# Keys of both batch pairs from unsplit weights, a third raw weight buffer, and scores of batch 0 ahead of the keys

### What does this kernel compute?

```python
x = x + tanh(g_xattn[0]) * attention0(layernorm(x), ctx, ctx)      # 8 heads of 32, no weights
x = x + tanh(g_ffn[0])   * relu_ffn(layernorm(x))
x = x + tanh(g_xattn[1]) * attention1(layernorm(x), ctx)           # 16 heads of 64
x = x + tanh(g_ffn[1])   * experts(layernorm(x))                   # 32 routed and 2 shared

# in attention1
q = (xn @ w_q).reshape(B, SQ, 16, 64)
kv = context @ w_kv                                                # keys and values
k, v = split(kv, 2)
scores = einsum('bqhd,bhkd->bhqk', q * SCALE, k)
```

### What does the change do?

The key units of both pairs multiply the key weights as loaded with the context as loaded, in float32. The split of the key weights, its eight subtractions and four roundings, goes away, with the buffers of the two parts. A third raw buffer takes the query weights, so that their load waits for nothing; the load of the output weights waits for the split of the values. The first loads stand in another order, and on TensorE the transposes of batches 0 and 1 and both scores of batch 0 stand ahead of the first key unit. The lists of VectorE, ScalarE and GpSimd are reordered too, and some steps of the second attention and of the router on TensorE.

```diff
+    BUFFER = (0, 1, 2, 1)
...
-        self.raw = sb("attn_w_raw", [P, 2, self.CHUNK])
+        self.allocate_chunks((self.VALUE,), sb)
+        self.raw = sb("attn_w_raw", [P, 3, self.CHUNK])
...
-        self.await_split(sp, c - 2)
-        if c == 2:
-            sp.wait_ge(self.projection_ready, QUARTERS)
-        sp.dma_start(self.raw[:, c % 2, :], self.k.a["attn_w"][c - 2]).then_inc(self.loaded[c % 2], 16)
+        if c == self.OUT:
+            self.await_split(sp, self.VALUE)
+        sp.dma_start(self.raw[:, self.BUFFER[c], :], self.k.a["attn_w"][c - 2]).then_inc(self.loaded[c % 2], 16)
...
-        if kind == "K" and p == 0:
-            for b in range(2):
+        if kind == "K":
+            for b in (2 * p, 2 * p + 1):
                 pe.wait_ge(k.ctxT_loaded[b], 16)
...
-                                    k.ctxT(0)[:, kk], start=kk == 0, stop=kk == K2 - 1)
+                                    k.ctxT(p)[:, kk], start=kk == 0, stop=kk == K2 - 1)
...
         def _(sp):
-            k.load_piece(sp, 'b1')
             k.load_piece(sp, 'x0')
             k.load_piece(sp, 'ctxT0')
+            k.load_piece(sp, 'b1')
+            k.load_piece(sp, 'x23')
             w.load_keys(sp, 0)
-            k.load_piece(sp, 'x23')
             w.load_keys(sp, 1)
+            w.load_keys(sp, 2)
...
         def _(dve):
+            norm0.moments(dve, 0)
             k.set_ones(dve)
-            norm0.moments(dve, 0)
             norm0.apply(dve, 0)
             norm0.moments(dve, 1)
+            norm0.apply(dve, 1)
             a0.queries(dve, 0)
-            norm0.apply(dve, 1)
...
         def _(act):
+            a0.mask_keys(act, 0)
+            a0.mask_keys(act, 1)
             w.context_high(act, 0)
-            a0.mask_keys(act, 0)
-            w.high(act, 0, 0)
-            a0.mask_keys(act, 1)
...
         def _(pe):
             k.warm_up(pe, 7)
             a0.transposed(pe, 0)
+            k.warm_up(pe, 2)
+            a0.transposed(pe, 1)
             k.warm_up(pe, 1)
+            a0.scores(pe, 0, 0)
+            a0.scores(pe, 0, 1)
             proj.fill(pe, 0)
-            a0.scores(pe, 0, 0)
-            a0.transposed(pe, 1)
-            a0.scores(pe, 0, 1)
-            proj.fill(pe, 1)
             a0.transposed(pe, 2)
             a0.transposed(pe, 3)
+            proj.fill(pe, 1)
             a0.scores(pe, 1, 0)
```

More of the change, by code:

```diff
@@ L226, in allocate_early @@
     def allocate_early(self, sb):
-        self.allocate_chunks((self.KEY, self.VALUE), sb)
-        self.raw = sb("attn_w_raw", [P, 2, self.CHUNK])
+        self.allocate_chunks((self.VALUE,), sb)
+        self.raw = sb("attn_w_raw", [P, 3, self.CHUNK])
     def load(self, sp, c):
-        self.await_split(sp, c - 2)
-        if c == 2:
-            sp.wait_ge(self.projection_ready, QUARTERS)
-        sp.dma_start(self.raw[:, c % 2, :], self.k.a["attn_w"][c - 2]).then_inc(self.loaded[c % 2], 16)
+        if c == self.OUT:
+            self.await_split(sp, self.VALUE)
+        sp.dma_start(self.raw[:, self.BUFFER[c], :], self.k.a["attn_w"][c - 2]).then_inc(self.loaded[c % 2], 16)
     def load_keys(self, sp, q):
@@ L250, in high @@
         at = self.quarter(q)
-        if c < 2:
-            act.wait_ge(self.key_loaded[q] if c == self.KEY else self.half_loaded[c][q // 2], 16)
+        if c == self.VALUE:
+            act.wait_ge(self.half_loaded[c][q // 2], 16)
         else:
             act.wait_ge(self.loaded[c % 2], 16)
-        act.activation(self.h[c][:, at], self.raw[:, c % 2, at], ACT.Copy).then_inc(self.high_done[c], 1)
+        act.activation(self.h[c][:, at], self.raw[:, self.BUFFER[c], at], ACT.Copy).then_inc(self.high_done[c], 1)
     def low(self, pool, c, i):
@@ L261, in low @@
         pool.wait_ge(self.high_done[c], i // 2 + 1)
-        pool.tensor_tensor(self.l[c][:, at], self.raw[:, c % 2, at], self.h[c][:, at].bitcast(F32), ALU.subtract)\
+        pool.tensor_tensor(self.l[c][:, at], self.raw[:, self.BUFFER[c], at], self.h[c][:, at].bitcast(F32), ALU.subtract)\
             .then_inc(self.low_done[c], 1)
@@ L335, in fill @@
                     ins = pe.matmul(bank[:, j * 2 * P:(j + 1) * 2 * P], raw[:, kk, j * P:j * P + P],
-                                    k.ctxT(0)[:, kk], start=kk == 0, stop=kk == K2 - 1)
+                                    k.ctxT(p)[:, kk], start=kk == 0, stop=kk == K2 - 1)
             ins.then_inc(self.ready, 1)
             return
[L339 to L347, removed]
+        w.await_split(pe, {"V": w.VALUE, "Q": w.QUERY}[kind])
+        if kind == "Q":
+            pe.wait_ge(self.x_low, p + 1)
+            wh, wl = w.part(w.QUERY)
             for j in range(2):
@@ L351, in fill @@
                     ins = three_passes(pe, bank[:, j * 2 * P:(j + 1) * 2 * P], wh[:, n, kk, cols], wl[:, n, kk, cols],
-                                       moving[0][:, kk, :], moving[1][:, kk, :], kk == 0, kk == K2 - 1)
+                                       self.xh[:, kk, :], self.xl[:, kk, :], kk == 0, kk == K2 - 1)
         else:
@@ L1303, in _ @@
         def _(sp):
-            k.load_piece(sp, 'b1')
             k.load_piece(sp, 'x0')
             k.load_piece(sp, 'ctxT0')
+            k.load_piece(sp, 'b1')
+            k.load_piece(sp, 'x23')
             w.load_keys(sp, 0)
-            k.load_piece(sp, 'x23')
             w.load_keys(sp, 1)
+            w.load_keys(sp, 2)
             k.load_piece(sp, 'ctxT23')
+            w.load_half(sp, 1, 0)
+            w.load_half(sp, 1, 1)
             k.load_context(sp, 0)
-            w.load_half(sp, 1, 0)
-            w.load_keys(sp, 2)
+            k.load_more_constants(sp)
+            w.load_keys(sp, 3)
             k.load_context(sp, 1)
-            w.load_half(sp, 1, 1)
-            w.load_keys(sp, 3)
-            k.load_more_constants(sp)
+            w.load(sp, 2)
             w.load(sp, 3)
-            w.load(sp, 2)
-            ex.load(sp, 2)
             ex.load(sp, 1)
             ex.load(sp, 0)
+            ex.load(sp, 2)
             ex.load(sp, 3)
@@ L1334, in _ @@
             norm0.inverse_deviation(pool, 1)
-            w.low(pool, 0, 0)
             norm0.inverse_deviation(pool, 2)
@@ L1338, in _ @@
             a0.mask_keys_pool(pool, 2)
+            a0.mask_keys_pool(pool, 3)
+            w.low(pool, 1, 0)
             w.context_low(pool, 0)
-            w.low(pool, 1, 0)
             w.low(pool, 1, 1)
             w.low(pool, 1, 2)
-            a0.mask_keys_pool(pool, 3)
             w.low(pool, 1, 3)
@@ L1347, in _ @@
             w.low(pool, 1, 6)
+            k.gate_biases(pool)
             w.low(pool, 1, 7)
-            k.gate_biases(pool)
-            w.low(pool, 0, 1)
             norm1.inverse_deviation(pool, 0)
[L1352 to L1355, removed]
+            ffn.hidden_biases(pool)
+            ffn.add_bias(pool, 0)
             norm1.inverse_deviation(pool, 1)
-            w.low(pool, 0, 6)
-            w.low(pool, 0, 7)
@@ L1359, in _ @@
[L1359 to L1364, removed]
             ffn.add_bias(pool, 1)
             w.low(pool, 2, 0)
+            w.low(pool, 2, 1)
+            w.low(pool, 3, 0)
+            w.low(pool, 3, 1)
+            w.low(pool, 3, 2)
+            w.low(pool, 2, 2)
             ffn.add_bias(pool, 2)
-            w.low(pool, 3, 2)
+            w.low(pool, 2, 3)
@@ L1369, in _ @@
+            norm1.inverse_deviation(pool, 2)
             norm1.inverse_deviation(pool, 3)
-            w.low(pool, 2, 1)
-            w.low(pool, 2, 2)
-            w.low(pool, 2, 3)
+            w.low(pool, 3, 3)
             w.low(pool, 2, 4)
+            w.low(pool, 3, 4)
+            w.context_low(pool, 1)
             w.low(pool, 2, 5)
             w.low(pool, 2, 6)
-            w.low(pool, 3, 3)
+            w.low(pool, 3, 5)
             norm2.inverse_deviation(pool, 0)
-            w.low(pool, 3, 4)
@@ L1379, in _ @@
-            w.low(pool, 3, 5)
-            w.low(pool, 2, 7)
-            a1.add_bias(pool, 0)
             w.low(pool, 3, 6)
             ffn.add_bias(pool, 3)
+            a1.add_bias(pool, 0)
+            w.low(pool, 2, 7)
+            norm2.inverse_deviation(pool, 1)
             w.low(pool, 3, 7)
-            norm2.inverse_deviation(pool, 1)
             ex.weights_low_third(pool, 0, 0)
             ex.weights_low_third(pool, 0, 1)
-            a1.add_bias(pool, 1)
-            ex.weights_low_third(pool, 0, 2)
@@ L1390, in _ @@
-            a1.add_bias(pool, 2)
             norm3.inverse_deviation(pool, 0)
             router.low(pool, 0)
+            a1.add_bias(pool, 1)
+            a1.add_bias(pool, 2)
+            a1.add_bias(pool, 3)
+            ex.weights_low_third(pool, 0, 2)
+            norm3.inverse_deviation(pool, 1)
             ex.weights_low_third(pool, 1, 0)
             ex.weights_low_third(pool, 1, 1)
-            norm3.inverse_deviation(pool, 1)
-            a1.add_bias(pool, 3)
             ex.weights_low_third(pool, 1, 2)
+            norm3.inverse_deviation(pool, 2)
@@ L1398, in _ @@
```

(133 more changed lines are left out.)

### What did one profiled run look like?

The page is one execution under the profiler, slowest core; times in us unless marked ns, Lnnn a source line. Parts: engine busy times, 40 slices in busy tenths (PEclk is TensorE's granted clock), DMA queues, the critical chain, the costliest instruction groups (busy, mean ns, idle before and its releaser), DMA issues.

```text
span 255.2 us, 4865 instructions; the slowest of 8 cores (252.8 to 255.2 us)
## 1 busy us (share of the span) xinstructions
PE 243.4 (95%) x1696; PEld 210.1 (82%) x1696; DVE 179.7 (70%) x385; ACT 146.9 (58%) x391; POOL 123.4 (48%) x140
## 2 busy tenths in 40 slices
PE   8599999899899999999999999999999999999994
PEld 6367769679797888998888888988898888888893
DVE  1495769875779998459784767677676868676776
ACT  3489898673899997262474535353535445353422
POOL 1479688781031131736789653534445353535202
PEclk9999999999999999999999999999999999999999
DMA  5971331000502000220334334242323333230002
GB/s 133 294 256 22 146 123 46 0 3 0 186 3 64 0 4 1 64 62 17 109 90 150 88 106 121 68 123 68 121 68 117 92 95 118 68 124 2 0 3 82
DMA packets 7799, 20.66 MB, mean 81 GB/s; under 512 B 864, under 2 KB 1632, under 8 KB 7520
## 3 DMA queue, kind: packets, MB, share of 16 engines
q1 hardware_dynamic: 7488, 20.09, 25.4%
q10 hardware_dynamic: 288, 0.26, 0.3%
HBM read 19.83 MB, written 0.52 MB: 80 GB/s over the span
## 4 chain that ended last, share of the span: by engine, by line
PE 85%; DVE 7%; DMA 3%; issue 1%; ACT 1%; DVEq 0%; SPq 0%; ACTq 0%
PE banks L68 23%; PE banks L70 22%; PE banks L69 22%; DMA attn_w_raw<-in_attn_keys 3%; PE banks L753 3%; PE banks L772 3%; PE banks L738 3%; PE banks L335 2%; PE banks L462 2%; PE banks L478 1%; DVE x_normed L201 1%; PE banks L488 1%; DVE f_g L674 1%; DVE block L1198 1%; PE banks L895 1%
## 5 line engine op out<-in xcount | busy, mean ns | idle before, releaser
L1157 POOL TENSOR_TENSOR w_low<-w_raw,w_high 128x768 fp32r<-128x768 f32 x29 | 53.7, 1853 | 52.0 <-ACT w_high L1120 52.0
L1135 ACT ACTIVATE gu_high<-gu 128x512 fp32r<-128x512 f32 (+1 forms) x35 | 21.5, 618 | 68.9 <-PE banks L70 63.3
L1198 DVE SCALAR_TENSOR_TENSOR block<-banks,combine,block 128x256 f32<-128x256 f32 x130 | 54.0, 478 | 1.7 <-PE banks L70 1.7
L70 PE MATMUL banks<-hT_low,w_high 128*128 128x512 f32 (+1 forms) x144 | 54.9, 381 | 0.0
L69 PE MATMUL banks<-hT_high,w_low 128*128 128x512 f32 (+1 forms) x144 | 54.7, 380 | 0.0
L68 PE MATMUL banks<-hT_high,w_high 128*128 128x512 f32 (+1 forms) x144 | 54.4, 378 | 0.1
L1167 DVE TENSOR_TENSOR gu<-silu,banks 128x512 f32<-128x512 f32 x34 | 23.4, 687 | 37.1 <-ACT silu L1127 37.0
L68 PE MATMUL banks<-w_high,gu_high 128*128 128x256 f32 x136 | 38.1, 280 | 0.5 <-DVE block L1198 0.5
L69 PE MATMUL banks<-w_high,gu_low 128*128 128x256 f32 x136 | 37.8, 278 | 0.0
L70 PE MATMUL banks<-w_low,gu_high 128*128 128x256 f32 x136 | 37.8, 278 | 0.0
L70 PEld LDWEIGHTS banks<-hT_low,w_high 128*128 128x128 f32 x144 | 27.1, 188 | 4.8
(11 more groups left out here) (154 smaller groups left out, 476.9 us busy)
## 6 DMA issues: line engine op xcount, KB each, us to landing
w_raw<-in_experts SPq DMA_DIRECT2D x34, 384.0 KB, 3.1
attn_w_raw<-in_attn_w SPq DMA_DIRECT2D x2, 1024.0 KB, 5.0
attn_w_raw<-in_attn_keys SPq DMA_DIRECT2D x4, 256.0 KB, 9.0
attn_w_raw<-in_attn_values SPq DMA_DIRECT2D x2, 512.0 KB, 10.3
constants_b<-in_pack_b SPq DMA_DIRECT2D x1, 607.0 KB, 11.3
ctx<-in_ctx SPq DMA_DIRECT2D x2, 256.0 KB, 9.4
block<-in_piece_b SPq DMA_DIRECT2D x1, 256.0 KB, 3.4
block<-in_piece_x SPq DMA_DIRECT2D x1, 256.0 KB, 8.1
```

What stands on the lines that cost most here:

```text
L70: return pe.matmul(out, ah, bl, start=False, stop=last)
L1135: act.activation(self.gh[:, e % 2, t], self.gu[:, e % 2, t], ACT.Copy).then_inc(s["hi_done"], 1)
L1157: pool.tensor_tensor(self.wl[:, r, :], self.raw[:, e % RAW, :], self.wh[:, r, :].bitcast(F32), ALU.subtract)\
L1198: dve.scalar_tensor_tensor(xb, self.outputs(e, b), self.router.comb[:, b, e:e + 1], xb, ALU.mult, ALU.add)\
```

### What were the times without the change?

| | before |
|---|---|
| time, median of 3 runs | 257.65 us (257.16 to 275.62) |
| the profiled execution's own time | 257.11 us |
| its span on the slowest core | 255.2 us |
| spans of the 8 cores | 252.8 to 255.2 us |
| TensorE products busy | 243.4 us, 95% of the span |
| VectorE busy | 179.7 us, 70% |
| ScalarE busy | 146.9 us, 58% |
| GpSimd busy | 123.4 us, 48% |
| TensorE's share of the chain that ended last | 85% |

### What did the forecast say?

TensorE was taken to bound the kernel nearly everywhere. Start -1.6, longer key units +1.2 and idle time given back -1.8 summed to -2.2 us against 257.4: 255.2 us, range 252.0 to 257.8.

### Did it help?

The edit cost 1.6% of the run time.

The changed kernel takes 261.56 us (median of 4 runs, 261.31 to 261.87) against 257.40 us: 1.0162 times the kernel before, with a 95% interval of 1.0144 to 1.018. A later comparison gave 261.43 against 256.67 us, 1.0181 (1.0166 to 1.0196). The predicted 255.2 us and its range up to 257.8 both miss.

The account below looks back on a forecast made before the run.

Parts of the forecast that it names:

- The start, forecast 1.6 us earlier: At the start: batch 0's scores, needing only x and context, come near 9 in idle time; batch 1's scores 1.6 us earlier.
- The key load as the limit: At the start: everything stood behind the load of the first key quarter, landing at 10.0, key unit from 10.14.
- Longer key units, forecast 1.2 us: Key units on TensorE: 1.73 us plain against 1.44 split; four units 0.29 longer each, 1.2 us more.
- Idle time given back at 50 to 70 us, forecast 1.8 us: Before the query units: of TensorE's 2.4 us idle, 1.8 comes back; the rest hangs on VectorE's norms.
- Experts unchanged, forecast to keep the shift: Experts behind the attention: unchanged, they keep whatever time shift the earlier stretches give; no size of their own.
- The slower case, forecast at 259.0: First attention: VectorE's chain sets the pace, early start given back by 40 us, longer key units and later load stay: 259.0 us.

### Why was the prediction wrong?

The main cause of the slower time, and the largest single part of it, is the memset of the warm-up's ones, moved behind the moments of batch 0 in VectorE's list. Moving this one line back in the changed kernel took it from 261.43 to 259.58 us, 1.85 of the 4.76 us that it stood above the kernel before in that set of runs. Moving it late in the kernel before, with nothing else changed, made that one 0.93% slower (0.59 to 1.26). The late memset and the keys as loaded together, without the rest of the change, made it 4.16 us slower. With the one line put back in the changed kernel 2.9 us were left. Its first transposed probabilities then came as early as before (15.39 against 15.33 us, mean of the cores), so these lie behind the start: in the stretch of the longer key units and reordered lists, in the experts, and behind the last product. The diff showed the two lines, and the prediction did not speak of them.

**The start, forecast 1.6 us earlier: the step that failed.** The prediction said that everything at the start stood behind the load of the first key quarter, that scores ahead of the keys need only x and the context, and that they would come near 9 in time that was idle. They came at 11.57 us (mean of the cores), and the first transposed probabilities 2.1 to 2.6 us later than before. The step left out that the scores also stand behind TensorE's own earlier list, the warm-up. The chain of the slowest core shows it: x lands at 2.9, the ones are set at 3.6, the warm-up runs from 3.93 to 9.86, and the first transposes come behind it. The Trainium skill (page "PSUM — Partial Sum Buffer", section "Engine vs sequencer instructions") has it that matmuls start in program order; this trace agrees, with transposes whose input was ready at 5.0 and that began at 9.7. The change also adds two warm-up products ahead of the scores, 0.87 us in this chain; no run took them out.

**The key load as the limit: true of one core in eight.** The chain that the prediction read is that of the slowest core, where TensorE waited 2.5 us for the load and the first key unit began at 10.14 us. On the other seven it began at 7.1 to 8.4, after waits for a key load of 0.6 us at most. TensorE's timeline of core 0 of the kernel before:

```profile
1.17 5.73 PE L132 MATMUL banks<-warm_ones 128*128 128x256 f32 x14 [1.17 <-DVE warm_ones L127]
6.74 0.38 PE L445 MATMUL banks<-block,x_normed 128*128 128x128 f32 x2
6.96 0.60 PE L132 MATMUL banks<-warm_ones 128*128 128x256 f32 x2
7.39 1.89 PE L335 MATMUL banks<-block,attn_w_raw 128*128 128x256 f32 x8
9.21 0.70 PE L462 MATMUL banks<-qT,a_qT 64*128 64x256 f32 x4
```

There TensorE goes from the warm-up through the transposes and the key unit to the scores without a wait, and the scores stand at 9.21: on this core there was no idle time to fill. With the memset put back first, the scores of the changed kernel came at 9.10 (mean) against 9.89, the key unit moved behind them, and the first transposed probabilities came at 15.39 against 15.33 us. So the early scores as such were worth nothing. They had swapped the wait for a load of keys for a wait for the load and the norm of batch 1, and behind them VectorE set the pace: on that kernel's slowest core it worked from 10.36 to 13.57 us on maxima, queries and norms, and only then could the transposes of the second pair and the second key unit follow.

**Longer key units, forecast 1.2 us: the mechanism was right, the size too large.** A key unit of the second pair took 1.73 us as loaded, and about 1.48 split (the first one of the kernel before ran from 38.65 to 40.13 us on the slowest core): 1.0 us for four. In the kernel with the late memset, the keys as loaded and the lists of before, only 0.3 of it (mean of the cores) reached the scores of the second attention: 0.7 where the kernel before had no wait among these units, and less where it had waited up to 0.75 us for the copy of a split unit.

**Idle time given back at 50 to 70 us, forecast 1.8 us: failed.** TensorE's idle time there went from 2.4 to 2.9 us on the slowest cores. Its longest waits there are for the normed x and for the low part of the transposed x, both from VectorE: with the change 1.7 (in two waits) and 1.1 us, before it 0.8 and 1.1:

```profile
PE banks L68 <- DVE xT_low L406: 1.1, 1, 1.1
PE banks L324 <- DVE x_normed L201: 0.8, 1, 0.8
```

Neither waited for a split of key weights or for the query weights. The prediction gave a part of this idle time to the norms, but only a quarter of it. The wait for the normed x grew by about 0.8 us with the reordered lists: two of VectorE's four normalisations took 0.77 to 0.83 us instead of 0.40 to 0.41, each begun while GpSimd was subtracting weights, on every core of the three profiles with these lists and on none of the two with the old ones at the full clock. That GpSimd's step slows them is argued from this; its list alone was not put back.

**Experts unchanged, forecast to keep the shift: failed by 0.9 to 1.3 us.** They took 135.69 us before, and 136.97 and 136.61 in two profiles with the change (means of the cores). 0.57 of this is on every core whose experts run at the old pace (136.25 instead of 135.68 us), at the full clock in all kernels with the reordered lists and in none with the old ones. Weight loads of core 1 of the changed kernel, and what ended the idle time before them:

```profile
123.02 0.19 PEld L68 LDWEIGHTS banks<-hT_high,w_high 128*128 128x128 f32 x1 [0.47 <-DVE gu L1161]
126.07 0.19 PEld L68 LDWEIGHTS banks<-hT_high,w_high 128*128 128x128 f32 x1 [0.45 <-DVE gu L1161]
```

The product of the third expert's gate and up waits on VectorE behind one routing step more than before, and TensorE waits for it; that this step alone is the reason was not tried. The rest is a slower pace on some cores, told below.

**The slower case, forecast at 259.0.** It had VectorE's chain give the early start back and the longer key units left, 1.6 us above the kernel before. That is the right account of the start with the memset put back, where nothing of it was gained. But that kernel still stood 2.9 us above the one before (259.58 against 256.67), and for the late warm-up this case had no term either.

### What carries over to other kernels?

A warm-up on an in-order engine is work on the critical path as soon as it starts late: whatever feeds it has to stand first in its own engine's list, ahead of anything that waits for a load. Before filling an idle time seen on the slowest core, look whether the other cores have it; a wait on one core in eight may be one slow transfer, not the design. And a diff that reorders every list has to be read line by line at its first lines, where little can yet overlap.

### What did the runs show of the hardware?

The experts run at one of two paces, core by core, in the same execution of the same program: 4.13 us an expert, or 4.18, the same over the first eight full-width experts as over the last eight. Over the expert stage that is 1.4 us (136.27 against 137.67 us). The slow pace was seen on no core of the one profile of the kernel before, on 4 and 2 of 8 in the two of the changed kernel, on 3 of the changed kernel with the memset put back, and on 1 of the kernel before with keys as loaded and a late memset. The granted clock of the cores does not tell them apart (1.000 on core 5, at the slow pace, as on core 1). Weight loads from 140 to 240 us, core 1 (pace 4.13) and core 6 (pace 4.18) of the changed kernel, count, busy us and mean ns:

```profile
L70 PEld LDWEIGHTS banks<-w_low,gu_high 128*128 128x128 f32 x96 | 18.1, 188 | 0.0
L68 PEld LDWEIGHTS banks<-w_high,gu_high 128*128 128x128 f32 x96 | 18.0, 188 | 1.0
```

```profile
L70 PEld LDWEIGHTS banks<-w_low,gu_high 128*128 128x128 f32 x96 | 18.4, 192 | 0.0
L68 PEld LDWEIGHTS banks<-w_high,gu_high 128*128 128x128 f32 x96 | 18.0, 188 | 1.1
```

One of the three groups of loads of the down products takes 4 ns longer in the slow pace. An expert has four such loads, so this is at most 16 of the 47 ns that it takes longer (4.180 against 4.133 us). What puts a core into it stays open, and so does whether the change makes it likelier.

The normalisation of one batch on VectorE (128x256 float32) before the query units took 0.40 to 0.41 us when no GpSimd step was under way at its start, and 0.77 to 0.83 when a GpSimd subtraction of weights was, in the same kernel, one right behind the other.

In the first set of runs, on one chip, the granted clock of the changed kernel with the memset put back was 0.81 to 0.83 from 50 to 60 us on the four cores of one die and 1.00 on the other four; in the other set, on another chip, it was 1.00 there for the changed kernel, with the same eight cores at work. The Trainium skill (page "TensorE: Matmul & The Clock Gate", section "Seeing it yourself") tells of a limit at 13/16 of the clock once three cores of a die run dense products. The 0.82 of the slowest core agrees with that level; the 1.00 of the other set, with all eight cores busy, does not agree with it as a rule, and the measurement decides. Whether the chip or its state made the difference stays open.
